# Layer 1 of a graph network: gathered rows added to the edge rows on VectorE ahead of the one-hot products

## Chip, cores and metric

The kernel runs on one core of a Trainium2 chip. The metric is the device time of one execution in microseconds (us), the median of several runs.

## The reference

There are 12,500 nodes with 128 features each and 212,500 edges, sorted by target node. Layer 0 sums weighted neighbours and applies one matrix; layer 1 sums, for each node, the rows of its neighbours and the rows of its edges, and puts the sum through a perceptron. All is float32.

```python
def _L0_gnn_ref(x, row, col, edge_vals, W, b):
    gathered = edge_vals[:, None] * x[col]
    ax = jax.ops.segment_sum(gathered, row, num_segments=N_NODES)
    return ax @ W + b

def _L1_gnn_ref(h, e_ij, src, dst, W1, b1, W2, b2, gamma, beta):
    neigh = jax.ops.segment_sum(h[src], dst, num_segments=N)
    u_edge = jax.ops.segment_sum(e_ij, dst, num_segments=N)
    u = neigh + u_edge
    hid = jax.nn.relu(u @ W1 + b1)
    out = hid @ W2 + b2 + h
    ...   # layer norm with gamma and beta
x = _layernorm(x + _L0_gnn_ref(x, src, dst, edge_weight, L0_gnn_W, L0_gnn_b), axis=-1)
x = _layernorm(x + _L1_gnn_ref(x, edge_attr_128, src, dst, L1_gnn_W1, ...), axis=-1)
```

## The kernel before

The work has four stages, one after the other. `prepare` loads and splits the edge lists. `sort_edges` (until about 1410 us) brings the weighted rows of layer 0 into lines by source bucket; GpSimd writes them out with indirect DMAs (L757), beside VectorE instructions that build one-hot matrices. `bucket_norm` (until about 1960 us) finishes layer 0 and writes its result, `x1_rows`. `gather_edges` (L1321) is layer 1, and the only stage that the change touches.

`gather_edges` goes through 119 sets of 1,792 edges (14 tiles of 128). Sets are ordered by target node, and one set reaches a window of at most 128 nodes. For each set:

- SyncE loads the 1,792 edge rows into `attr` (896 KB, `load_attr`, L1468, through `load_set`, L1297).
- GpSimd gathers the rows of the source nodes into `rows` with indirect DMAs (L1520). In the 64 sets "by rows" it starts 14 of them, one for each tile, from `x1_rows` (L1537). In the 55 sets "by lines" it starts 4, each of 128 lines of four rows, from `x1_lines` (L1533). ScalarE makes the indices three sets ahead (`indices`, L1664). `rows` has four buffers.
- VectorE makes the one-hot matrix `hot` (target node of each edge against the window) one set ahead, in two halves (`heat`, L1758), and for a set by lines also `slot_hot` for the 16 slots of the gathered lines (`line_heat`, L1769).
- TensorE sums in PSUM (`ps_sum`): `attrs` (L1588) multiplies 14 tiles of edge rows by `hot`, `others` (L1600) multiplies the gathered rows by `hot` (14 tiles) or `slot_hot` (16 slots).
- VectorE adds the sum to `ut`, the table of all nodes in SBUF (`add`, L1818).

Sets 0 to 51 go by rows, since the lines are not there yet: in sets 0 to 49 the kernel also makes them. TensorE spreads positions (`spread`, L1546), VectorE compares them (`line_nodes`, L1776), TensorE multiplies (`fill`, L1558), ScalarE copies the result (`keep`, L1679), SyncE stores it (`store_lines`, L1478) and loads the next `own_rows` (`load_rows`, L1471). Sets 52 to 99 are mixed: every fourth goes by rows, the other three by lines (`place_of`, L1406). Sets 100 to 118 go by lines. From set 24 on, one bucket of 128 nodes beside each set goes through the perceptron (`hidden`, L1571; `output`, L1579; on VectorE `first_part`, `second_part`, `third_part`, L1797 to L1816; its input rows `own` come by `load_own`, L1475).

The order on each engine is written out by hand, in a function `one(step, ...)` for each: SyncE L1487, GpSimd L1521, TensorE L1615, ScalarE L1705, VectorE L1829. Every engine works strictly in this order. On VectorE a step makes `hot` for the next set and ends with the `add` of its own set. On SyncE a step first waits for `attr_used`, which TensorE raises after the 14 products of `attrs`, and loads the edge rows two sets ahead; then come `own`, the stores and `own_rows`. The last set is not full: its rows come in four DMAs, and SyncE waits for all of them (L1317). GpSimd waits for its indices and for `used`, which TensorE raises when a set is finished; `used` starts at 4, so it can be four sets ahead.

In this stage `iota`, the normalized row `unit` and the values `val` lie in a PSUM bank, `own_bank` (L1353 to L1355).

Of the kernel before, what the change touches and what calls it, by code (L numbers as in the profile page):

```python
# [7 lines left out]
ALU = mybir.AluOpType  # L8
# [3 lines left out]
P = 128  # L12
# [1308 lines left out]
def gather_edges(nc, s, kept, x1_rows, x1_lines, edge_attr, ut, out):  # L1321
# [6 lines left out]
    with ExitStack() as ctx:  # L1328
        sb, ps, sem = allocator(nc, ctx, kept.signals)
        index = sb("r_index", [P, 4, SLOTS], I32)  # L1330
        rows = sb("r_rows", [P, 4, SLOTS, P])
        attr = sb("r_attr", [P, 2, TILES * P])
        hot = sb("r_hot", [P, 2, TILES, P])
# [27 lines left out]
        index_ready = sem("r_index_ready")  # L1361
        lines_bounded = sem("r_lines_bounded")
        rows_gathered = [sem(f"r_rows_gathered{i}") for i in range(4)]
        attr_loaded = [sem(f"r_attr_loaded{i}") for i in range(2)]
        lots_loaded = sem("r_lots_loaded")
        attr_used = sem("r_attr_used")
        halves_ready = sem("r_halves_ready")
# [64 lines left out]
        def steps(one):  # L1432
# [10 lines left out]
            def run(engine):  # L1443
                full = pairs // 4 * 4
                rounds(engine, 0, s.lag, False, True)
                single(s.lag, s.lag + 4, True)
                rounds(engine, s.lag + 4, full, True, True)
                single(full, ALONE + 4, True)
                rounds(engine, ALONE + 4, ALL - 4, True, False)
                single(ALL - 4, ALL, False)  # L1450
                rounds(engine, ALL, s.sets // 4 * 4, True, False)
                single(s.sets // 4 * 4, s.sets, False)
            return run
# [13 lines left out]
        def _(sp):  # L1467
            def load_attr(n, u):  # L1468
                load_set(sp, s, edge_attr, attr[:, u], n, attr_loaded[u], lots_loaded)

# [16 lines left out]
            def one(step, mlp, late, made):  # L1487
                n, q = step[0:2]
                if has(n + 2):
                    sp.wait_ge(attr_used, n + 1)  # L1490
                    passed(sp, kept)
                    load_attr(n + 2, q % 2)
                if mlp:
# [13 lines left out]
            load_attr(1, 1)  # L1507
            load_own(0, 0)
            sp.wait_ge(bare_set, 1)
            sp.dma_start(x1_lines[s.buckets * ROOM:s.buckets * ROOM + 1, :], bare[:]).then_inc(bare_stored, 16)  # L1510
# [31 lines left out]
        def _(pe):  # L1542
# [44 lines left out]

            def attrs(n, q, j, low, high):  # L1588
                u = q % 2
                if low == 0:  # L1590
                    pe.wait_ge(attr_loaded[u], j * 32 + (q // 2 * 16 + 16))

                    pe.wait_ge(sums_added, n + 1)
                    pe.wait_ge(hot_ready, n + 1)
                for t in range(low, high):
                    done = pe.matmul(ps_sum[u][:, 0:P], attr[:, u, t * P:(t + 1) * P], hot[:, u, t, :], start=t == 0, stop=False)  # L1596
                if high == TILES:
                    done.then_inc(attr_used, 1)

            def others(step, low, high):  # L1600
                n, q = step[0:2]
                u = q % 2
                at, lines = place_of(step)
                count = SLOTS if lines else TILES
                if low == 0:
                    if lines:
                        pe.wait_ge(slot_hot_ready, at - (DIRECT - 1))
                    pe.wait_ge(rows_gathered[q], landed(step))
                for t in range(low, min(high, count)):
                    done = pe.matmul(ps_sum[u][:, 0:P], rows[:, q, t, :], (slot_hot if lines else hot)[:, u, t, :],  # L1610
                                     start=False, stop=t == count - 1)
                if high >= count:
                    done.then_inc(used, 1)

            def one(step, mlp, late, made):  # L1615
# [6 lines left out]
                def make(at):  # L1622
# [3 lines left out]
                    if 0 < at <= len(todo):  # L1626
                        k, u, i, part = todo[at - 1]
                        fill(k, u, i, part, n)
                attrs(n, q, j, 0, 4)
                make_first(todo)  # L1630
                attrs(n, q, j, 4, 9)
                if mlp:
                    hidden(i)
                attrs(n, q, j, 9, TILES)
                make(1)
# [117 lines left out]
        def _(dve):  # L1753
# [15 lines left out]
            def line_heat(step):  # L1769
# [4 lines left out]
                                  at.unsqueeze(2).to_broadcast([P, SLOTS, P]), ALU.is_equal).then_inc(slot_hot_ready, 1)  # L1774

            def line_nodes(k, u, part):  # L1776
                t = tile(k, part)
                h = at_of(u, part)
                dve.wait_ge(at_spread, t + 1)
                dve.wait_ge(lines_made, t + 1)  # L1780
                dve.tensor_scalar(at_hot[:, h, :], ps_at[h][:], node_of[:], None, ALU.is_equal).then_inc(at_hot_ready, 1)  # L1781
# [47 lines left out]
            def one(step, mlp, late, made):  # L1829
# [27 lines left out]
                if late:  # L1857
                    third_part(i - 1)
                add(step)
            dve.tensor_copy(iota, kept.iota[:]).then_inc(iota_ready, 1)  # L1860
# [6 lines left out]
            dve.memset(bare[:], 0.0).then_inc(bare_set, 1)  # L1867
            dve.tensor_scalar(kept.lines[:], kept.lines[:], float(s.buckets * ROOM), None, ALU.min).then_inc(lines_bounded, 1)
            steps(one)(dve)
            for i in range(beside_sets - 1, s.buckets):  # L1870
# [489 lines left out]
```

## Time and profile before

| | us |
|---|---|
| median of 3 runs | 3539.09 (3536.04 to 3545.64) |
| profiled execution, its own time | 3537.78 |
| its span, first to last instruction | 3536.0 |

| engine | busy us | share |
|---|---|---|
| TensorE (PE) | 3033.8 | 86% |
| VectorE (DVE) | 2456.8 | 69% |
| GpSimd (POOL) | 2025.3 | 57% |
| ScalarE (ACT) | 1396.5 | 39% |

The mean granted TensorE clock is 0.935. These shares are averages over four stages with different limits. A row of the view by line says for a group of instructions how often it ran, its mean duration, and what ended the idle time of its engine ahead of it; "issue" is time in which nothing in the profile was waited for. A row of the timeline gives the start, the duration, engine, line, operation, names and shapes, and in brackets the idle time ahead of it and its releaser. PE is the matmul itself, PEld its weight load. One `pe.matmul` in the code is two PE instructions here.

### The profile page before, as it was taken

Reading aid. Unit: us, or ns where it says so; the run is one execution under the profiler, and the core shown is the slowest. Engines: PE = TensorE matmul, PEld = TensorE weight load, DVE = VectorE, ACT = ScalarE, POOL = GpSimd, SP = SyncE. Lnnn points to the kernel's source line nnn. Section 1 sums busy time; section 2 is a strip of 40 time slices with the busy share of each in tenths; the row PEclk is TensorE's granted clock in tenths of the full one; section 3 lists DMA queues with packets and bytes.
Section 4 is the critical chain, followed back from the end, with each engine's and each line's share of the span. In section 5 each row is a group of like instructions: output and inputs, shape, how many; then the busy total and the mean of one; then the engine's idle time right before and its main releaser. Section 6 shows DMA issues by size and latency. Waiting matters only on the chain. (4 is left out here: it accounts for less than half of the span.)

```text
span 3536.0 us, 85019 instructions
## 1 busy us (share of the span) xinstructions
PE 3033.8 (86%) x27502; PEld 2921.3 (83%) x27502; DVE 2456.8 (69%) x4899; ACT 1396.5 (39%) x4298; POOL 2025.3 (57%) x1852
## 2 busy tenths in 40 slices
PE   3888888888888886899999688889999979999997
PEld 3788888878788876888888687878898879999996
DVE  5788888888888886677777333335555547878885
ACT  2566666666666665222222122223333312222221
POOL 2666666666666665222124577777777777676540
PEclk9788888898998899999999899999999989999998
DMA  9333333333333323888888466666666657676762
GB/s 351 146 151 148 147 149 151 148 151 145 151 148 145 116 103 118 270 282 280 274 276 261 146 206 196 210 192 217 209 215 212 209 170 237 224 236 230 238 228 84
DMA packets 334000, 686.77 MB, mean 194 GB/s; under 512 B 42260, under 2 KB 120980, under 8 KB 333910
## 3 DMA queue, kind: packets, MB, share of 16 engines
q1 hardware_dynamic: 206248, 420.58, 34.0%
q0 software_dynamic: 84352, 245.17, 21.0%
q10 hardware_dynamic: 43310, 19.90, 2.0%
q8 instruction: 47, 0.77, 0.1%
q14 instruction: 43, 0.35, 0.0%
HBM read 388.30 MB, written 297.18 MB: 194 GB/s over the span
## 5 line engine op out<-in xcount | busy, mean ns | idle before, releaser
L1537 POOL DMA_INDIRECT r_rows<-x_rows,r_index x896 | 848.0, 946 | 320.8 <-issue 273.3
L830 PE MATMUL a_ps_rows<-a_window,a_at_hot 128*128 128x128 f32 x3808 | 608.6, 310 | 190.3 <-DVE a_at_hot L1037 184.9
L830 PEld LDWEIGHTS a_ps_rows<-a_window,a_at_hot 128*128 128x128 f32 x3808 | 535.0, 217 | 212.0 <-issue 145.1
L757 POOL DMA_INDIRECT lines<-a_rows,a_target x476 | 505.8, 1063 | 341.6 <-ACT a_rows L917 263.6
L917 ACT ACTIVATE a_rows<-a_ps_rows,a_weight 128x128 f32<-128x128 f32 x1904 | 545.1, 371 | 307.0 <-PE a_ps_rows L830 302.6
L1199 PE MATMUL b_ps_ax<-b_hot,b_part 128*128 128x128 f32 x3920 | 463.8, 278 | 45.2 <-DVE b_hot L1264 44.4
L1199 PEld LDWEIGHTS b_ps_ax<-b_hot,b_part 128*128 128x128 f32 x3920 | 447.9, 193 | 57.4 <-DVE b_hot L1264 31.6
L1781 DVE TENSOR_SCALAR r_at_hot<-r_ps_at,r_node_of 128x512 f32<-128x512 f32 x295 | 221.4, 750 | 367.2 <-PE r_ps_at L1554 347.9
L1596 PE MATMUL r_ps_sum<-r_hot,r_attr 128*128 128x128 f32 x3332 | 422.4, 278 | 26.6 <-SPq L1318 13.4
L701 POOL TENSOR_TENSOR a_picked<-a_hot,a_own_rank 128x1372 f32<-128x1372 bf16 x119 | 322.6, 2711 | 189.4 <-DVE a_picked L965 184.7
L1596 PEld LDWEIGHTS r_ps_sum<-r_hot,r_attr 128*128 128x128 f32 x3332 | 397.4, 194 | 26.9 <-SPq L1318 13.6
L1684 ACT ACTIVATE r_stage<-r_ps_lines 128x512 f32<-128x512 f32 x295 | 176.2, 597 | 591.7 <-PE r_ps_lines L1567 582.6
L1567 PE MATMUL r_ps_lines<-r_own_rows,r_at_hot 128*128 128x128 f32 x2360 | 338.1, 287 | 38.0 <-ACT r_stage L1684 32.7
L1037 DVE TENSOR_SCALAR a_at_hot<-a_ps_at,a_node_of 128x512 f32<-128x512 f32 x476 | 344.8, 745 | 31.8 <-PE a_ps_at L819 28.2
L1249 POOL TENSOR_TENSOR b_xin<-b_xin,b_all 128x128 f32<-128x128 f32 x98 | 118.4, 1208 | 412.5 <-DMA b_xin<-x_dram 412.5
L1567 PEld LDWEIGHTS r_ps_lines<-r_own_rows,r_at_hot 128*128 128x128 f32 x2360 | 293.7, 196 | 54.5 <-issue 53.0
L1610 PE MATMUL r_ps_sum<-r_hot,r_rows 128*128 128x128 f32 x1792 | 258.2, 290 | 88.8 <-DMA r_rows<-x_rows,r_index 88.3
L996 DVE TENSOR_REDUCE a_place<-a_picked 128x14 f32<-128x1568 f32 x119 | 212.5, 1786 | 172.4 <-POOL a_picked L701 172.4
L1610 PEld LDWEIGHTS r_ps_sum<-r_hot,r_rows 128*128 128x128 f32 x1792 | 232.5, 203 | 99.0 <-DMA r_rows<-x_rows,r_index 96.8
L1264 DVE TENSOR_TENSOR b_hot<-b_low,b_part 128x2560 f32<-128x2560 f32 x98 | 277.2, 2829 | 22.7 <-DMA b_part<-lines 15.4
L1533 POOL DMA_INDIRECT r_rows<-x_lines,r_index x220 | 208.4, 947 | 143.3 <-ACT r_index L1669 83.0
L1765 DVE TENSOR_TENSOR r_hot<-r_own_bank,srel 128x896 f32<-128x896 f32 x238 | 257.7, 1083 | 1.9 <-issue 0.3
(175 smaller groups left out, 4789.4 us busy)
## 6 DMA issues: line engine op xcount, KB each, us to landing
b_part<-lines SPq DMA_DIRECT2D x98, 1320.0 KB, 7.8
r_attr<-edge_attr_dram SPq DMA_DIRECT2D x118, 896.0 KB
x_lines<-r_stage SPq DMA_DIRECT2D x98, 768.0 KB
x_lines<-empty_line SPq DMA_DIRECT2D x98, 512.0 KB
lines<-empty_line SPq DMA_DIRECT2D x6, 4224.0 KB, 30.6
r_rows<-x_rows,r_index POOLq DMA_INDIRECT x896
a_window<-x_dram SPq DMA_DIRECT2D x119, 64.0 KB, 1.8
lines<-a_rows,a_target POOLq DMA_INDIRECT x476
```

Of the source, the lines that this page charges most:

```text
L701: pool.tensor_tensor(picked[:, :, 0:B], hot[:, u], own_rank[:, u, :].unsqueeze(1).to_broadcast([P, TILES, B]), ALU.mult).then_inc(picked_r ...
L757: pool.indirect_dma_start(lines, bass.IndirectOffsetOnAxis(target[:, q, g:g + 1], 0), rows[:, q, g, :], None)\
L830: done = pe.matmul(ps_rows[g % 2][:, r * P:(r + 1) * P], at_hot[:, g, r * P:(r + 1) * P], window[:, q, :], start=True, stop=True)
L917: act.activation(rows[:, q, g, r * P:(r + 1) * P], ps_rows[g % 2][:, r * P:(r + 1) * P], ACT.Copy, scale=weight[:, q % 2, c:c + 1]).then_i ...
L1037: dve.tensor_scalar(at_hot[:, g, :], ps_at[g % 2][:], node_of[:], None, ALU.is_equal).then_inc(at_hot_ready, 1)
L1199: done = pe.matmul(ps_ax[u][:, 0:P], part[:, q, i, r * P:(r + 1) * P], hot[:, u, i, r, :], start=(i, r) == (0, 0), stop=(i, r) == (RUNS - ...
L1264: dve.tensor_tensor(hot[:, u], low[:].unsqueeze(1).unsqueeze(1).to_broadcast([P, RUNS, RUN, P]), part[:, q, :, RUN * P:RUN * P + RUN].unsq ...
L1537: pool.indirect_dma_start(rows[:, q, t, :], None, x1_rows, bass.IndirectOffsetOnAxis(index[:, q, t:t + 1], 0)).then_inc(rows_gathered[q], 16)
L1567: done = pe.matmul(ps_lines[:, r * P:(r + 1) * P], at_hot[:, h, r * P:(r + 1) * P], own_rows[:, u, :], start=True, stop=True)
L1596: done = pe.matmul(ps_sum[u][:, 0:P], attr[:, u, t * P:(t + 1) * P], hot[:, u, t, :], start=t == 0, stop=False)
L1610: done = pe.matmul(ps_sum[u][:, 0:P], rows[:, q, t, :], (slot_hot if lines else hot)[:, u, t, :], start=False, stop=t == count - 1)
L1765: done = dve.tensor_tensor(hot[:, u, low:high, :], iota.unsqueeze(1).to_broadcast([P, high - low, P]), at.unsqueeze(2).to_broadcast([P, hi ...
```

## The change

In the 64 sets by rows, VectorE adds the 14 gathered tiles to the 14 tiles of edge rows in SBUF, in one instruction of 128x1792 elements, in place (`join`), and TensorE makes the 14 products with `hot` once, on the sums; `others` does nothing in these sets. The join of set n+1 stands on VectorE at the end of step n, ahead of `add`. TensorE waits for it, with the new semaphore `rows_joined`, ahead of the first product of the set. `attr` has four buffers in place of two: sets 0 to 3 are loaded at the start, and set n+4 is loaded when set n is finished (`used`), which replaces `attr_used`. The last rounds are unrolled four sets earlier.

```diff
-        attr = sb("r_attr", [P, 2, TILES * P])
+        attr = sb("r_attr", [P, 4, TILES * P])
...
+        rows_joined = sem("r_rows_joined")
...
-        attr_loaded = [sem(f"r_attr_loaded{i}") for i in range(2)]
+        attr_loaded = [sem(f"r_attr_loaded{i}") for i in range(4)]
...
-        attr_used = sem("r_attr_used")
...
-                rounds(engine, ALL, s.sets // 4 * 4, True, False)
-                single(s.sets // 4 * 4, s.sets, False)
+                rounds(engine, ALL, s.sets // 4 * 4 - 4, True, False)
+                single(s.sets // 4 * 4 - 4, s.sets, False)
...
 # SyncE, one()
-                if has(n + 2):
-                    sp.wait_ge(attr_used, n + 1)
+                if has(n + 4):
+                    sp.wait_ge(used, n + 5)
                     passed(sp, kept)
-                    load_attr(n + 2, q % 2)
+                    load_attr(n + 4, q)
...
             load_own(0, 0)
+            load_attr(2, 2)
+            load_attr(3, 3)
...
 # TensorE
-            def attrs(n, q, j, low, high):
+            def attrs(step, low, high):
+                n, q, j = step[0:3]
                 u = q % 2
+                lines = place_of(step)[1]
                 if low == 0:
-                    pe.wait_ge(attr_loaded[u], j * 32 + (q // 2 * 16 + 16))
+                    pe.wait_ge(attr_loaded[q], j * 16 + 16)
 
                     pe.wait_ge(sums_added, n + 1)
                     pe.wait_ge(hot_ready, n + 1)
+                    if not lines:
+                        pe.wait_ge(rows_joined, place_of(step)[0] + 1)
                 for t in range(low, high):
-                    done = pe.matmul(ps_sum[u][:, 0:P], attr[:, u, t * P:(t + 1) * P], hot[:, u, t, :], start=t == 0, stop=False)
-                if high == TILES:
-                    done.then_inc(attr_used, 1)
+                    done = pe.matmul(ps_sum[u][:, 0:P], attr[:, q, t * P:(t + 1) * P], hot[:, u, t, :],
+                                     start=t == 0, stop=not lines and t == TILES - 1)
+                if high == TILES and not lines:
+                    done.then_inc(used, 1)
 
             def others(step, low, high):
                 n, q = step[0:2]
                 u = q % 2
                 at, lines = place_of(step)
-                count = SLOTS if lines else TILES
+                if not lines:
+                    return
...
 # VectorE
+            def join(step):
+                q, j = step[1:3]
+                dve.wait_ge(rows_gathered[q], landed(step))
+                passed(dve, kept)
+                dve.wait_ge(attr_loaded[q], j * 16 + 16)
+                passed(dve, kept)
+                dve.tensor_tensor(attr[:, q, :], attr[:, q, :], rows[:, q, 0:TILES, :].rearrange("p t f -> p (t f)"), ALU.add)\
+                    .then_inc(rows_joined, 1)
...
                 if late:
                     third_part(i - 1)
+                if has(n + 1) and not place_of(ahead(step, 1))[1]:
+                    join(ahead(step, 1))
                 add(step)
...
+            join((0, 0, 0, 0))
             steps(one)(dve)
```

## Rows read from the trace of the kernel before

**Rows 1.** Busy time by stretch: us, then each engine's busy us (instructions), clock, DMA.
```profile
2450.00:2850.00 400.00, 374.89 (x3343) 357.06 (x3344) 225.39 (x487) 125.40 (x342) 302.58 (x320) 1.00 0.67 211
2930.00:3290.00 360.00, 360.00 (x3088) 350.34 (x3088) 285.69 (x633) 77.63 (x280) 250.18 (x266) 1.00 0.70 233
```
**Rows 2.** The gather line L1537 from 1960 to 2880 us: durations min/median/max, idle before.
```profile
L1537 POOL DMA_INDIRECT r_rows<-x_rows,r_index x732: 941/947/1632, 1964.2 to 2879.0; - x183
...
  issue: 222.9, 731
```
**Rows 3.** Timeline of TensorE: the first edge products of sets 34 and 35.
```profile
2575.53 1.06 PE L1596 MATMUL r_ps_sum<-r_hot,r_attr 128*128 128x128 f32 x8
...
2592.39 1.06 PE L1596 MATMUL r_ps_sum<-r_hot,r_attr 128*128 128x128 f32 x8
```
**Rows 4.** The chain of waits: set 52's gathered rows, then starts of sets 53, 54, 56, 57, 60.
```profile
2894.08 3.64 PE r_ps_sum L1610 x16
...
2900.57 2.01 PE r_ps_sum L1596 x18
...
2909.66 2.01 PE r_ps_sum L1596 x18
...
2927.85 2.01 PE r_ps_sum L1596 x18
...
2936.50 2.01 PE r_ps_sum L1596 x18
...
2963.78 1.23 PE r_ps_sum L1596 x11
```
**Rows 5.** VectorE's groups of `gather_edges`: count, busy us, mean ns of one, idle before.
```profile
L1765 DVE TENSOR_TENSOR r_hot<-r_own_bank,srel 128x896 f32<-128x896 f32 x238 | 257.7, 1083 | 1.9 <-issue 0.3
...
L1773 DVE TENSOR_TENSOR r_slot_hot<-r_own_bank,rel_slots 128x2048 f32<-128x2048 f32 x55 | 125.4, 2279 | 0.0
```
**Rows 6.** Timeline of VectorE: the additions to `ut` of sets 65, 66 and 67.
```profile
3018.39 0.29 DVE L1827 TENSOR_TENSOR ut<-ut,r_ps_sum 128x128 f32 x1 [0.79 <-issue]
...
3027.43 0.29 DVE L1827 TENSOR_TENSOR ut<-ut,r_ps_sum 128x128 f32 x1 [0.73 <-issue]
...
3035.89 0.29 DVE L1827 TENSOR_TENSOR ut<-ut,r_ps_sum 128x128 f32 x1 [2.46 <-PE r_ps_sum L1610]
```
**Rows 7.** Timeline of the first stage: VectorE instructions with two SBUF inputs, and GpSimd's starts.
```profile
601.94 0.96 POOL L757 DMA_INDIRECT lines<-a_rows,a_target  x1 [0.30 <-issue]
...
602.75 1.08 DVE L1007 TENSOR_TENSOR a_row_hot<-a_row_of,a_row 128x1792 bf16<-128x1792 bf16 x1
...
604.49 0.74 DVE L1016 TENSOR_TENSOR a_sent<-a_col_hot,a_wide_values 128x1120 bf16<-128x1120 bf16 x1
604.96 1.11 POOL L757 DMA_INDIRECT lines<-a_rows,a_target  x1 [2.06 <-ACT a_rows L917]
...
614.00 1.08 DVE L1007 TENSOR_TENSOR a_row_hot<-a_row_of,a_row 128x1792 bf16<-128x1792 bf16 x1
614.24 1.67 POOL L757 DMA_INDIRECT lines<-a_rows,a_target  x1 [0.30 <-issue]
```
**Rows 8.** Timeline: last gather starts of sets 14 and 52, and TensorE after waiting for them.
```profile
2226.29 0.94 POOL L1537 DMA_INDIRECT r_rows<-x_rows,r_index  x1 [0.30 <-issue]
...
2230.80 0.38 PE L1610 MATMUL r_ps_sum<-r_hot,r_rows 128*128 128x128 f32 x1 [2.72 <-DMA r_rows<-x_rows,r_index]
...
2891.54 0.95 POOL L1537 DMA_INDIRECT r_rows<-x_rows,r_index  x1 [0.30 <-issue]
...
2894.08 1.22 PE L1610 MATMUL r_ps_sum<-r_hot,r_rows 128*128 128x128 f32 x4 [6.78 <-DMA r_rows<-x_rows,r_index]
```
**Rows 9.** Timeline at the end: set 118's edge rows, TensorE's next product, VectorE's wait for `own`.
```profile
3472.75 1.24 SPq L1315 DMA_DIRECT2D r_attr<-edge_attr_dram  x4
...
3500.20 4.21 PE L1596 MATMUL r_ps_sum<-r_hot,r_attr 128*128 128x128 f32 x18 [13.38 <-SPq L1318]
...
3502.11 0.30 DVE L1800 TENSOR_TENSOR r_own_bank<-r_ps_out,r_own 128x128 f32<-128x128 f32 x1 [14.76 <-DMA r_own<-x_rows]
```

More of the change, by code:

```diff
@@ L1467, in _, with load_attr @@
         def _(sp):
-            def load_attr(n, u):
-                load_set(sp, s, edge_attr, attr[:, u], n, attr_loaded[u], lots_loaded)
+            def load_attr(n, q):
+                load_set(sp, s, edge_attr, attr[:, q], n, attr_loaded[q], lots_loaded)
             def load_rows(k, u):
@@ L1603, in others @@
                 at, lines = place_of(step)
-                count = SLOTS if lines else TILES
+                if not lines:
+                    return
                 if low == 0:
-                    if lines:
-                        pe.wait_ge(slot_hot_ready, at - (DIRECT - 1))
+                    pe.wait_ge(slot_hot_ready, at - (DIRECT - 1))
                     pe.wait_ge(rows_gathered[q], landed(step))
[L1609 to L1612, printed above, removed]
+                for t in range(low, high):
+                    done = pe.matmul(ps_sum[u][:, 0:P], rows[:, q, t, :], slot_hot[:, u, t, :],
+                                     start=False, stop=t == SLOTS - 1)
+                if high == SLOTS:
                     done.then_inc(used, 1)
@@ L1628, in make @@
                         fill(k, u, i, part, n)
-                attrs(n, q, j, 0, 4)
+                attrs(step, 0, 4)
                 make_first(todo)
-                attrs(n, q, j, 4, 9)
+                attrs(step, 4, 9)
                 if mlp:
                     hidden(i)
-                attrs(n, q, j, 9, TILES)
+                attrs(step, 9, TILES)
                 make(1)
```

## The prediction

> **What bounds the kernel now.** Only the last stage, `gather_edges`, is changed, so I first cut the span into stretches and read the busy time of each engine. From 2450 to 2850 us GpSimd starts 320 gathers in 400 us, and from 2930 to 3290 us TensorE is busy all the time [rows 1]. "Busy" hides the first of these: GpSimd's 302.6 us are three quarters of that stretch. The gather line itself says more. Up to 2880 us its 732 gathers follow one another with an idle of 0.30 us each, put down to "issue", that is, to nothing that it waited for [rows 2]. (2879.0 - 1964.2 - 0.7) / 731 gives one start every 1.2505 us; the 0.7 us is the one long issue of 1632 ns. So a set gathered by rows costs GpSimd 14 x 1.2505 = 17.51 us, and sets 0 to 52 take what GpSimd takes. What TensorE does beside it is shorter: set 34, with lines to make and a perceptron, runs from 2575.53 to 2592.39, 16.86 us [rows 3].
>
> The chain of waits changes hands when set 52's rows land. From then on it is TensorE without a gap: 9.09 us for a set gathered by lines (2900.57 to 2909.66), 8.65 for one by rows (2927.85 to 2936.50), 35.93 for four (2927.85 to 2963.78) [rows 4]. GpSimd needs 14 + 3 x 4 = 26 starts for those four sets, 32.51 us.
>
> **What the change removes.** Each call of `pe.matmul` here is two PE instructions, 28 for 14 tiles. 18 of them take 2.01 us [rows 4], 0.1117 us each at a granted clock of 1.00 (2.4 GHz). So 14 calls are 3.13 us of TensorE, in 64 sets. In sets 0 to 51 that is worth nothing: GpSimd's starts cover it, and if that cover were gone it would be at most 3.13 us a set. In the mix a round of four falls from 35.93 to 32.80 us of TensorE.
>
> **What it adds to VectorE.** One `tensor_tensor` of 128x1792 f32. The nearest rows are 1083 ns at 896 elements and 2279 ns at 2048 [rows 5]; the line through them gives 2.01 us. Both have one input in PSUM; with two from SBUF I take 2.03, and 2.07 with the semaphore. Its time on VectorE: in the mix, from one addition to `ut` to the next is 9.04 us with 0.73 idle, 8.31 of work; in the step ahead of a set by rows 8.46 with 2.46 idle, 6.00 of work [rows 6]. The join goes into the latter: 8.07. A round is 3 x 8.31 + 8.07 = 33.0 us, just above TensorE's 32.80.
>
> **What it adds to GpSimd's path.** This is the term that decides. The new instruction is the only large one of VectorE in this stage that reads both inputs from SBUF (iota, the unit row and the sums lie in PSUM). The first stage has such instructions beside GpSimd's indirect DMAs. A start of 0.96 us is the undisturbed one, also when `a_row_hot` begins 0.81 us after it. But `a_row_hot` running from 614.00 to 615.08 turned the start of 614.24 into 1.67 us, and `a_sent`, up to 605.23, that of 604.96 into 1.11 us [rows 7]. Both fit one rule: the start ends 0.83 us after the VectorE instruction does, so the delay is (end of the instruction - start) - 0.13: 0.71 and 0.14 against 0.71 and 0.15 measured. The join lasts longer than the distance of two starts, so some start always falls into it. If it begins p after the last start, the next is held 2.03 - (1.25 - p) - 0.13 = 0.65 + p. p is 0 to 1.25: the ends are 0.65 and 1.90 us. A join begins when its rows have landed. TensorE saw them 4.51 us after the last start in set 14 and 2.54 in set 52 [rows 8], which give p = 0.76 and 0.04; over the 38 sets in which TensorE stood for rows, set 52 the last of them, the mean of 0.65 + p is 1.29. I take **1.28 us a join**. Nothing covers it: GpSimd has no slack in sets 0 to 51.
>
> The page "SBUF — State Buffer" of the Trainium skill, section "Who interferes with whom", says that a VectorE instruction with two SBUF inputs contends with a GpSimd instruction that reads SBUF; by that sentence the index read of each gather is what waits, and this trace agrees with its 0.71 us; the sum would be the one below. The same section infers that `tensor_tensor` leaves descriptor generation alone, as that needs the write interface; by that one the term is zero, and the time that of rival 1.
>
> **What it moves.** Edge rows are loaded four sets ahead, when set n is finished, no longer two ahead in the middle of set n. SyncE is in order: behind that wait now stand the load of `own` and the stores of lines made in set n with the loads of `own_rows`; ScalarE's next copies and TensorE's next line products wait for those. They come some us later and then compete with 896 KB of edge rows. In sets 0 to 49 GpSimd's longer period covers that: nothing. TensorE's edge products now wait for the join, but VectorE does it ahead of its addition, where it stood idle for TensorE.
>
> At the end, set 118's edge rows (four DMAs, SyncE standing until all land) were started at 3472.75 and TensorE stood 13.38 us for them until 3500.20; the next `own` landed at 3502.11 [rows 9]. Now they are started when set 114 is finished, about 13 us earlier, so TensorE would find them. But SyncE stands 27 us as before, and behind it is the `own` of bucket 91, which VectorE needs ahead of set 117's hot matrix. On the old clock set 117 ended at 3500.20 - 13.38 = 3486.8, so set 114 at 3486.8 - 3 x 9.09 = 3459.5; + 27.4 for the load is 3487, + 2 for `own` 3489, + 5 for VectorE up to the hot matrix (an estimate, within its 6.00 of work a step) 3494, + 9.09 for set 117 3503, against 3500.2. I take +2 us; the ends are -13 (the wait simply goes) and +5.
>
> **The sum**, against the profiled execution's own 3537.8 us (span 3536.0; the median of the runs is 3539.1, 1.3 above it):
> - sets 0 to 51: 52 x 1.28 = +66.6
> - set 52: from landing it took 2900.57 - 2894.08 = 6.49. Now join 2.07, 8.65 - 3.13 = 5.52 of products, and the first 16 at half clock, as now (3.64 in place of 1.79): 9.44, so +2.9. Shift +69.5.
> - sets 56 to 96, ten rounds: GpSimd 32.51 + 1.28 = 33.8 a round, above VectorE's 33.0 and TensorE's 32.8. Set 56's last start is at 2891.54 + 66.6 + 1.28 + 32.5 = 2991.9, it lands at 2994.5; + 338 + 2.07 = 3334.6 for TensorE's start of set 96, which was 2927.85 + 359.3 = 3287.2. Shift +47.4.
> - set 96's own products -3.1, sets 97 to 117 none, end +2.
> Together +46: **3584 us**. A tenth of a us per join is 6.2 us of the whole.
>
> **Rivals.**
> 1. The join doesn't hold gathers (f32 against the first stage's bf16, or indices are fetched otherwise here). Then sets 0 to 51 cost what they did and the mix takes VectorE's 33.0 a round: start of set 56 at 2927.85 + 2.9 = 2930.8, of set 96 at 3260.8 against 3287.2, -26.4; -3.1, +2: -27, **3510**. Faster; it decides from a delay below 0.52 us a join (27 / 52). For it: no gather of this stage was held by VectorE's PSUM instructions. Against: the held starts of the first stage [rows 7], whose sizes fit to some 0.01 us. Chance 0.13. (It is what the inference on `tensor_tensor` in "SBUF — State Buffer" of the Trainium skill, section "Who interferes with whom", would give.)
> 2. Delay as forecast, but in sets 24 to 49 TensorE's and VectorE's chain becomes longer than 18.8 us: late `own_rows`, the join no longer in idle time, products at half clock after each stand. At 20.5 us: 26 x 1.7 = 44, of which sets 50 and 51, without lines to make and so at VectorE's 8.3 us, win back 2 x (18.8 - 8.3) = 21: +23, **3607**. For it: 16.86 was near 17.51 already. Against: 3.1 us of products are gone. Chance 0.12.
> 3. Joins begin just behind a start, as by set 52's landing: 0.69 a join. 36 for sets 0 to 51, 33.2 a round: +9, **3547**. Chance 0.08.
> The forecast has 0.62, and 0.05 is for what I don't see.
>
> **Numbers.** The forecast alone, with 1.28 ± 0.3 a join, is 3565 to 3603. The range 3545 to 3612 adds rivals 2 and 3 and leaves out rival 1. A measurement here tells 0.3% (11 us) from no change. Slower by more: forecast, rival 2, half of 3 and most of the rest, 0.82; the same 0.05; faster 0.13.
>
> **What would show it.** GpSimd's gather line: median still 947 ns, but some 64 starts near 1.6 to 2.9 us, mean near 1.04, and 18.8 us for a set. The join near 2.0 us. The step to the mix about 66 us later. In the mix, rounds of 33.8 us and TensorE waiting for the join. At the end TensorE standing ahead of set 117 in place of 118. The prediction is wrong if the gather line has no long starts, if sets 0 to 51 stay at 17.5 us each, or if TensorE's sets there, and not GpSimd's, set the pace.

## The result, and the profile after

The changed kernel takes **3613.77 us** (median of 4 runs, 3605.59 to 3614.32) against 3541.84 us before on the same chip: ratio 1.0199, 95% interval 1.0178 to 1.0221. The forecast was 3584 and the upper end of the range 3612, so the time is slower, as forecast, and lies 1.8 us above the range. The profiled execution took 3614.14 us (span 3612.4), 76.4 us more than that of before. Cut at the starts of five instructions, its time went here:

| stretch (us) | before | after | difference | forecast |
|---|---|---|---|---|
| first instruction to the first gather | 1964.2 | 1973.4 | +9.2 | 0 |
| to set 52's last gather start | 927.35 | 987.52 | +60.2 | +66.6 |
| to set 52's addition to `ut` | 9.26 | 13.67 | +4.4 | +2.9 |
| mix, to set 96's addition | 395.27 | 392.98 | -2.3 | -25.2 |
| sets 97 to 118, to the last addition | 216.01 | 223.44 | +7.4 | +2 with the next |
| to the end of the span | 23.9 | 21.4 | -2.5 | |

The first stretch is code that the change doesn't touch. In the profiled executions of the twelve experiments it took 1967.0 to 1973.7 us, 1969.8 in the mean, and only before's took less. So some 6 of the 9.2 us are a low execution of before, and the rest is in the same spread.

**The gathers.** The gather line (L1539, the same line as in [rows 2]), count, durations min/median/max, then its idle time and who waited:

```profile
L1539 POOL DMA_INDIRECT r_rows<-x_rows,r_index x896: 942/947/2799, 1973.4 to 3350.4; - x180
...
  issue: 272.1, 881
...
  DVE r_attr L1789: 167.9, 46
```

Median and idle per start (272.1 / 881 = 0.31 us) are those of before; the longest start is 2.8 us. Two joins as the timeline has them, VectorE first, then GpSimd:

```profile
2161.24 2.02 DVE L1789 TENSOR_TENSOR r_attr<-r_attr,r_rows 128x1792 f32<-128x1792 f32 x1 [3.56 <-DMA r_rows<-x_rows,r_index]
...
2181.23 2.03 DVE L1789 TENSOR_TENSOR r_attr<-r_attr,r_rows 128x1792 f32<-128x1792 f32 x1 [3.20 <-DMA r_rows<-x_rows,r_index]
```
```profile
2160.32 0.95 POOL L1539 DMA_INDIRECT r_rows<-x_rows,r_index  x1 [0.30 <-issue]
2161.57 2.51 POOL L1539 DMA_INDIRECT r_rows<-x_rows,r_index  x1 [0.30 <-ACT r_index L1678]
2164.39 0.94 POOL L1539 DMA_INDIRECT r_rows<-x_rows,r_index  x1 [0.30 <-issue]
...
2181.89 2.18 POOL L1539 DMA_INDIRECT r_rows<-x_rows,r_index  x1 [0.30 <-ACT r_index L1678]
```

By the prediction's rule the start of 2161.57 is held 2161.24 + 2.02 - 2161.57 - 0.13 = 1.56 us, and it took 2.51 - 0.95 = 1.56. That of 2181.89 is held 1.24, measured 1.23. Each of the 64 joins has exactly one long start beside it, no start is long without one, and the rule gives all 64 to 0.01 us. The 52 ahead of set 52's last start hold GpSimd for 60.5 us together, measured as the start's duration less 0.947 us, and that is the +60.2 of the table. In busy time by stretch, as in [rows 1], TensorE falls from 375 to 305 us of 400 and from 360 to 339 us of 360:

```profile
2450.00:2850.00 400.00, 304.52 (x2537) 281.86 (x2534) 247.77 (x468) 120.44 (x321) 308.48 (x301) 0.96 0.63 198
3000.00:3360.00 360.00, 339.14 (x2827) 323.62 (x2827) 306.70 (x644) 77.81 (x281) 259.37 (x264) 1.00 0.70 232
```

**The mix.** VectorE's additions, as in [rows 6]:

```profile
3109.11 0.29 DVE L1843 TENSOR_TENSOR ut<-ut,r_ps_sum 128x128 f32 x1 [0.32 <-PE r_ps_sum L1617]
...
3118.60 0.29 DVE L1843 TENSOR_TENSOR ut<-ut,r_ps_sum 128x128 f32 x1 [0.81 <-issue]
...
3154.29 0.29 DVE L1843 TENSOR_TENSOR ut<-ut,r_ps_sum 128x128 f32 x1 [0.81 <-issue]
```

From 3118.60 to 3154.29 a round takes 35.69 us; it was 35.93 and was forecast at 33.8. Waits from 3020 to 3360 us, nine and a half rounds (total us, times, longest), VectorE's and then TensorE's:

```profile
DVE ut L1843 <- issue: 22.2, 29, 0.8
DVE r_both L1804 <- DVE r_stats L1801: 8.8, 58, 0.2
DVE ut L1843 <- PE r_ps_sum L1617: 3.0, 10, 0.3
```
```profile
PE r_ps_hid L1577 <- DVE ut L1843: 14.1, 9, 1.6
PE r_ps_sum L1602 <- DVE r_hot L1772: 3.5, 9, 0.4
```

TensorE now waits for VectorE, 1.6 us once a round for `ut` and 0.4 for `hot`. VectorE waits for TensorE 3.0 us in all; in the kernel before it did so for 2.46 us once a round [rows 6]. What it has beside that is 22.2 us of "issue" ahead of `add`, 29 times 0.77 us.

**The end**, as in [rows 9]; from SyncE, VectorE and TensorE:

```profile
3529.99 1.23 SPq L1315 DMA_DIRECT2D r_attr<-edge_attr_dram  x4
...
3563.82 0.30 DVE L1816 TENSOR_TENSOR r_own_bank<-r_ps_out,r_own 128x128 f32<-128x128 f32 x1 [24.31 <-DMA r_own<-x_rows]
...
3566.20 2.08 PE L1587 MATMUL r_ps_out<-w_sb,r_hid 128*128 128x128 f32 x8 [21.40 <-ACT r_hid L1700]
```

The stand has moved from TensorE's edge rows to VectorE's `own`, and is longer: SyncE starts its next `own` at 3561.90, 31.9 us after 3529.99.

### The profile page after: what moved, and what is told of

It reads as the page before. It is cut to its first block and busy times, and to the rows that moved or that the text cites. A ratio compares the mean times of both kernels' runs of the same rounds, so it can differ in the third digit from the quotient of the medians.

```text
span 3612.4 us, 81642 instructions
## 1 busy us (share of the span) xinstructions
PE 2898.5 (80%) x25710; PEld 2764.6 (77%) x25710; DVE 2574.9 (71%) x4963; ACT 1398.2 (39%) x4298; POOL 2086.7 (58%) x1852
## 5 line engine op out<-in xcount | busy, mean ns | idle before, releaser
L1539 POOL DMA_INDIRECT r_rows<-x_rows,r_index x896 | 908.2, 1014 | 317.0 <-issue 272.1
L1602 PE MATMUL r_ps_sum<-r_hot,r_attr 128*128 128x128 f32 x3332 | 481.9, 302 | 171.7 <-DVE r_attr L1789 167.7
L1602 PEld LDWEIGHTS r_ps_sum<-r_hot,r_attr 128*128 128x128 f32 x3332 | 449.8, 215 | 182.7 <-issue 181.0
L1569 PEld LDWEIGHTS r_ps_lines<-r_own_rows,r_at_hot 128*128 128x128 f32 x2360 | 285.9, 191 | 179.4 <-issue 179.4
L1249 POOL TENSOR_TENSOR b_xin<-b_xin,b_all 128x128 f32<-128x128 f32 x98 | 106.5, 1087 | 424.6 <-DMA b_xin<-x_dram 424.6
L1535 POOL DMA_INDIRECT r_rows<-x_lines,r_index x220 | 220.2, 1001 | 140.7 <-ACT r_index L1676 77.7
L1789 DVE TENSOR_TENSOR r_attr<-r_attr,r_rows 128x1792 f32<-128x1792 f32 x64 | 129.8, 2028 | 168.3 <-DMA r_rows<-x_rows,r_index 167.9
L1617 PE MATMUL r_ps_sum<-r_slot_hot,r_rows 128*128 128x128 f32 x1760 | 221.7, 279 | 0.0
```

Source lines behind the costliest of these rows:

```text
L1539: pool.indirect_dma_start(rows[:, q, t, :], None, x1_rows, bass.IndirectOffsetOnAxis(index[:, q, t:t + 1], 0)).then_inc(rows_gathered[q], 16)
L1569: done = pe.matmul(ps_lines[:, r * P:(r + 1) * P], at_hot[:, h, r * P:(r + 1) * P], own_rows[:, u, :], start=True, stop=True)
L1602: done = pe.matmul(ps_sum[u][:, 0:P], attr[:, q, t * P:(t + 1) * P], hot[:, u, t, :], start=t == 0, stop=not lines and t == TILES - 1)
L1617: done = pe.matmul(ps_sum[u][:, 0:P], rows[:, q, t, :], slot_hot[:, u, t, :], start=False, stop=t == SLOTS - 1)
```

## The experiments

Each kernel was profiled once and timed beside the kernel before, on three chips; the kernel before took 3541.2 to 3543.8 us there, so medians of different rows can be compared to about 3 us. One table first, of the profiled executions, cut as above (us); "median" is of all runs, and "ratio" is the time against before, with its 95% interval.

| kernel | first gather | sets 0-52 | set 52 | mix | 97-118 | rest | median | ratio |
|---|---|---|---|---|---|---|---|---|
| before | 1964.2 | 927.3 | 9.3 | 395.3 | 216.0 | 23.9 | 3541.84 | 1 |
| after | 1973.4 | 987.5 | 13.7 | 393.0 | 223.4 | 21.4 | 3613.77 | 1.0199 (1.0178 to 1.0221) |
| e1_one_input | 1969.3 | 925.5 | 13.6 | 393.0 | 222.9 | 21.1 | 3549.92 | 1.0033 (1.0021 to 1.0046) |
| e2_early_add | 1968.8 | 986.6 | 11.9 | 384.3 | 225.7 | 20.4 | 3602.49 | 1.0182 (1.0165 to 1.0199) |
| e3_last_free | 1968.5 | 988.5 | 13.6 | 393.0 | 222.4 | 24.2 | 3611.69 | 1.0208 (1.0190 to 1.0226) |
| e4_buffers_only | 1973.7 | 1070.1 | 25.1 | 395.3 | 224.6 | 24.4 | 3701.41 | 1.0450 (1.0427 to 1.0474) |
| e5_lots_split | 1968.7 | 991.1 | 13.6 | 392.2 | 198.9 | 21.4 | 3588.01 | 1.0135 (1.0118 to 1.0152) |
| e6_early_register | 1968.9 | 981.3 | 12.9 | 385.6 | 223.6 | 24.4 | 3597.78 | 1.0152 (1.0135 to 1.0169) |
| e7_four_pieces | 1970.5 | 938.4 | 13.5 | 392.2 | 222.0 | 21.4 | 3561.44 | 1.0056 (1.0040 to 1.0073) |
| e8_buffers_on_edge | 1967.0 | 925.1 | 9.7 | 395.3 | 221.1 | 21.3 | 3542.57 | 1.0010 (1.0000 to 1.0019) |
| e9_before_lots | 1969.3 | 925.5 | 10.7 | 395.3 | 200.1 | 24.1 | 3526.78 | 0.9948 (0.9934 to 0.9962) |
| e10_buffers_lots | 1971.0 | 925.3 | 10.0 | 395.3 | 200.1 | 24.3 | 3526.48 | 0.9951 (0.9937 to 0.9964) |
| e11_mix_join | 1970.9 | 926.7 | 13.2 | 393.3 | 198.9 | 21.1 | 3524.84 | 0.9948 (0.9934 to 0.9962) |
| e12_mix_join_early | 1970.5 | 925.3 | 11.5 | 382.8 | 200.8 | 22.6 | 3514.70 | 0.9917 (0.9903 to 0.9931) |

### Is it the second SBUF input that holds the gathers?

e1 gives the join its second input from PSUM. The gathered rows are then left out of the sums.

```diff
-                dve.tensor_tensor(attr[:, q, :], attr[:, q, :], rows[:, q, 0:TILES, :].rearrange("p t f -> p (t f)"), ALU.add)\
+                at = attr[:, q, :].rearrange("p (t f) -> p t f", f=P)
+                dve.tensor_tensor(at, at, iota.unsqueeze(1).to_broadcast([P, TILES, P]), ALU.add)\
                     .then_inc(rows_joined, 1)
```

> VectorE's join keeps its place, its waits and its 1,792 elements, but its second input is the iota row in PSUM in place of the gathered rows in SBUF; so the gathered rows are left out of the sums. Theory (two SBUF inputs hold a gather's start): none of the 896 starts is long, set 52's last gather starts 927 us after the first (as before, 987.5 with the change), the mix stays at 35.7 us a round, and the whole is some 60 us under the changed kernel, about 3553. Rival (the waits and the later stores slow sets 0 to 51, not the ports): the starts may be short, but set 52's last gather still starts near 987 us and the whole stays near 3613.

Its join and its gather line:

```profile
L1790 DVE TENSOR_TENSOR r_attr<-r_attr,r_own_bank x64: 2009/2022/2023, 1988.6 to 3290.3; 128x1792 f32<-128x1792 f32 x64
```
```profile
L1539 POOL DMA_INDIRECT r_rows<-x_rows,r_index x896: 938/944/1284, 1969.3 to 3283.8; - x180
```

The join takes the same 2.02 us, at the same place, and no start is held by it: sets 0 to 52 are back at 925.5 us. That is the whole of the 60 us. This join doesn't read the buffer of the gathered rows any more either; but the held starts of [rows 7] stand beside instructions that read other tiles, so it is the second SBUF input and not that buffer. The mix keeps its 393.0, so held gathers don't set the mix.

e7 cuts the join into instructions of 4, 4, 4 and 2 tiles.

```diff
-                dve.tensor_tensor(attr[:, q, :], attr[:, q, :], rows[:, q, 0:TILES, :].rearrange("p t f -> p (t f)"), ALU.add)\
-                    .then_inc(rows_joined, 1)
+                for low in range(0, TILES, 4):
+                    high = min(low + 4, TILES)
+                    at = attr[:, q, low * P:high * P]
+                    done = dve.tensor_tensor(at, at, rows[:, q, low:high, :].rearrange("p t f -> p (t f)"), ALU.add)
+                done.then_inc(rows_joined, 1)
```

> The join is made in pieces of 4, 4, 4 and 2 tiles in place of one instruction. Theory of the lock (a gather's start waits for the end of the one VectorE instruction that runs when it reads its index): a piece takes about 0.6 us, so a start is held at most about 0.5 us by it and some fall into no piece; per join 0.3 to 0.4 us in place of 1.13, sets 0 to 52 some 40 us shorter, the whole about 3573. Rival (what counts is the whole time for which VectorE reads two inputs from SBUF, as the next piece takes the port at once): sets 0 to 52 still 60 us above the kernel before, the whole 3612 or somewhat above for three more instructions a set.

The longest start falls from 2799 to 1467 ns. A join of four pieces beside two starts, VectorE and GpSimd:

```profile
2417.27 2.27 DVE L1792 TENSOR_TENSOR r_attr<-r_attr,r_rows 128x512 f32<-128x512 f32 x4 [3.20 <-DMA r_rows<-x_rows,r_index]
```
```profile
2417.32 1.46 POOL L1539 DMA_INDIRECT r_rows<-x_rows,r_index  x1 [0.30 <-issue]
2419.09 0.94 POOL L1539 DMA_INDIRECT r_rows<-x_rows,r_index  x1 [0.30 <-issue]
```

The pieces read SBUF for longer than the one instruction (2.27 us against 2.02), yet the starts of sets 0 to 51 are held 12.7 us together in place of 60.5, 0.24 a join, and in 12 of the 52 joins none is held. A start waits for the end of the piece that runs, and goes ahead between pieces. The expectation (0.3 to 0.4) was on the right side and too careful; the rival, total reading time, falls.

### Where does the mix's gain stay?

Two theories: the order of VectorE's step makes TensorE late (e2), or VectorE is simply full, with its register load counted (e6). That load (`value_load`) reads from SBUF the place in `ut` to which the sum is added, and the profile doesn't count it as busy. e2 puts `add` ahead of the lines' hot matrix in the step of a set by rows:

```diff
+                soon = has(n + 1) and place_of(ahead(step, 1))[1] and not place_of(step)[1]
+                if soon:
+                    add(step)
                 if has(n + 1) and place_of(ahead(step, 1))[1]:
                     line_heat(ahead(step, 1))
...
-                add(step)
+                if not soon:
+                    add(step)
```

> In the mix, in the step of a set by rows, VectorE adds its sum to ut ahead of making slot_hot for the next set, not behind it. Theory (a round is VectorE's step of the set by rows, 9.5 us, in series with TensorE's three sets by lines, because the perceptron of the next set waits for that addition): TensorE's 1.58 us wait at the first perceptron product goes, a round falls from 35.69 to about 33.5 to 34 us, eleven rounds, some 20 us off the whole, about 3593. Rival (VectorE is simply full, or held gathers set the round): a round stays within 0.3 us of 35.7 and so does the whole.

> VectorE loads the register for its addition to ut before the third part of the hot matrix and the join, in place of right ahead of the addition. Theory (the 0.73 us of idle put down to issue ahead of each addition is VectorE's own time and VectorE is full in the mix): the idle of 0.73 falls to about 0.1 or moves elsewhere under other work, a round of four sets falls from 35.7 us to 33 to 33.5, ten rounds give 22 us, whole about 3591. Rival (the round is set by the order in which TensorE and VectorE wait for each other, or the load costs the same wherever it stands): the round stays within 0.3 us of 35.7, the whole at 3610 to 3614.

e6 takes the `value_load` of `kept.first` out of `add` and makes it earlier, as `first_of`:

```diff
+            def first_of(step):
+                return dve.value_load(kept.first[0:1, bass.ds(place_of(step)[0], 1)], min_val=0, max_val=s.nodes - WIN)
...
                 make(5)
+                first = first_of(step)
                 if late:
                     third_part(i - 1)
...
-                add(step)
+                add(step, first)
```

Each gains less than was expected. e2's round is 34.99 us and e6's 34.96, in place of 35.69, where 33 to 34 had been named. In e6 the idle ahead of `add` is gone or has turned into a wait for TensorE:

```profile
3086.95 0.29 DVE L1845 TENSOR_TENSOR ut<-ut,r_ps_sum 128x128 f32 x1 [0.69 <-PE r_ps_sum L1617]
...
3096.04 0.29 DVE L1845 TENSOR_TENSOR ut<-ut,r_ps_sum 128x128 f32 x1 [0.99 <-PE r_ps_sum L1617]
...
3104.79 0.29 DVE L1845 TENSOR_TENSOR ut<-ut,r_ps_sum 128x128 f32 x1
```

So the 0.77 us belongs to the register load, as the theory has it, and a load made earlier, behind other instructions, leaves no idle time. But that gives 0.73 a round and not 3 x 0.77: from 3020 to 3360 us VectorE now waits for TensorE 15.5 us in all and TensorE for VectorE 13.6. Neither edit alone settles it; e12, below, has both.

### What stands at the end?

e3 lets SyncE go on past the last set's rows, so that `own` is started at once; TensorE waits for the rows itself.

```diff
-    sp.wait_ge(lots_loaded, 16 * len(lots))
-    sp.sem_inc(loaded, 16)
...
-                    pe.wait_ge(attr_loaded[q], j * 16 + 16)
+                    if isinstance(n, int) and n == s.sets - 1:
+                        pe.wait_ge(lots_loaded, 64)
+                    else:
+                        pe.wait_ge(attr_loaded[q], j * 16 + 16)
```

> SyncE no longer stands until the last set's four loads have landed; TensorE waits for them itself. Theory (the 24.3 us in which VectorE waited for own, and TensorE for VectorE, come from SyncE's stand): the wait for own goes; TensorE runs sets 116 and 117 and then waits some 14 us for the loads alone. Set 118 begins about 20 us earlier; 3594. Rival (the loads themselves are what everything waits for): within 3 us of the changed kernel.

```profile
3525.92 1.23 SPq L1315 DMA_DIRECT2D r_attr<-edge_attr_dram  x4
3527.26 34.34 SPq L1473 DMA_DIRECT2D r_own<-x_rows  x3
```
```profile
3557.72 0.30 DVE L1816 TENSOR_TENSOR r_own_bank<-r_ps_out,r_own 128x128 f32<-128x128 f32 x1 [22.28 <-DMA r_own<-x_rows]
```

`own` is started at 3527.26, 1.3 us behind the edge rows, and lands 30 us later all the same, so the time stays where the rival had it. The wait is in the transfer, not in SyncE. In the changed kernel the DMAs do almost nothing in that stand (the last two numbers are the share of 16 DMA engines and GB/s):

```profile
3540.00:3560.00 20.00, 4.80 (x43) 4.61 (x42) 0.00 (x0) 0.00 (x0) 0.00 (x0) 0.71 0.08 34
```

The share of 0.08 is 1.3 engines of 16. Of the four DMAs of the last set, the two large ones have 74 and 53 partitions. e5 sends 64, 10, 48 and 5 instead.

```diff
-    lots = [(out[0:whole, :], last[0:whole * TILES, :].rearrange("(p k) f -> p (k f)", k=TILES))]
+    even = whole // 16 * 16
+    lots = [(out[low:high, :], last[low * TILES:high * TILES, :].rearrange("(p k) f -> p (k f)", k=TILES))
+            for low, high in ((0, even), (even, whole)) if low < high]
...
-    if filled < P:
-        lots += [(out[filled:P, :], other[filled:P, :])]
+    even = -(-filled // 16) * 16
+    lots += [(out[low:high, :], other[low:high, :]) for low, high in ((filled, even), (even, P)) if low < high]
```

> The last set's edge rows go in six DMAs in place of four: 64 and 48 partitions (multiples of 16) apart from the remaining 10 and 5. Theory (a DMA of 74 or 53 partitions is moved by very few of the 16 DMA engines, and the load of bucket 91's own rows queues behind it): SyncE stands some 5 to 10 us in place of 31.9 for these rows, VectorE's wait of 24.3 us for the own rows goes, and the whole is about 22 us below the changed kernel, some 3590. Rival (something else holds the load, such as the rows themselves being slow to come from memory): the stand stays near 30 us and the time stays at 3612.

```profile
3527.99 2.39 SPq L1317 DMA_DIRECT2D r_attr<-edge_attr_dram  x6
3536.70 0.92 SPq L1478 DMA_DIRECT2D r_own<-x_rows  x2
```

SyncE is through after 8.7 us in place of 31.9, for the same bytes, and sets 97 to 118 take 198.9 us in place of 223.4. e9 does the same to the kernel before, which has two buffers:

> The kernel before with nothing changed but the last set's edge rows in six DMAs (64, 10, 48 and 5 partitions and the two single ones) in place of four. Theory (a DMA whose partitions are no multiple of 16 is moved at the rate of very few DMA engines): TensorE's stand of 13.4 us ahead of set 118 goes, and the wait for own rows behind it: 13 to 20 us faster, 3520 to 3528. Rival (the gain of 22 to 26 us in the changed kernel came from its four buffers): within 3 us of 3541.

It gains 15.9 us in the same stretch, 216.0 to 200.1. The page "DMA: Bandwidth & Descriptors" of the Trainium skill, section "Why a DMA increments its semaphore by 16 and not by 1", says that a DMA goes to the largest number of engines up to 16 that divides its outermost size. By that rule 74 partitions go to 2 engines, 53 to 1, and 64 and 48 to 16; this trace agrees, with 8.7 us against 31.9 and the 0.08 above.

### What do four buffers and their load order cost?

e4 is the kernel before with four buffers and SyncE's wait for the finished set, as the change has it; e8 has four buffers, with the wait on `attr_used`; e10 is e8 with e5's six DMAs. The diff is e4's against before; in e8 the line with `attr_used` stays.

```diff
-        attr = sb("r_attr", [P, 2, TILES * P])
+        attr = sb("r_attr", [P, 4, TILES * P])
...
                 if has(n + 4):
-                    sp.wait_ge(attr_used, n + 1)
+                    sp.wait_ge(used, n + 5)
                     passed(sp, kept)
                     load_attr(n + 4, q)
```

> The kernel before with four buffers for edge rows, loaded four sets ahead when a set is finished; no join, 28 products as before. Theory (the join costs, not the loads): sets 0 to 51 within 3 us of before, the mix at 35.93 us a round, the end 3 to 8 us longer by SyncE's earlier and longer stand; 3540 to 3550. Rival (the later stores and own_rows behind the used wait slow sets 0 to 51): set 52's last gather starts over 940 us after the first, in place of 927, and the whole is above 3555.

> The kernel before with four buffers of edge rows, loaded four sets ahead when the edge products of set n are made (not when set n is finished), and without the join. Theory (what cost 160 us in the kernel with the buffers alone was SyncE's wait until the set's end, with stores and loads of made lines queued behind it): within 3 us of the kernel before up to set 96, and at the end TensorE's stand for set 118's rows of 13.4 us goes or turns into a stand for own rows ahead of set 117: whole 3530 to 3548. Rival (loads four sets ahead themselves delay the lines' loads): over 3560.

> The kernel with four buffers loaded at the edge products (no join), and the last set's edge rows in six DMAs. Theory: the last 22 sets take 199 us as in the changed kernel with six DMAs, in place of 221: 3519 to 3522, no better than two buffers with six DMAs. Rival: four buffers are worth something of their own, over 5 us less than two buffers with six DMAs.

e4 takes 160 us more than before, where I had expected 3540 to 3550 us and named the cause as the rival; 143 of them are in sets 0 to 52. TensorE's waits from 1960 to 2960 us begin with:

```profile
PE r_ps_lines L1568 <- DMA r_own_rows<-x_rows: 168.2, 45, 5.5
```

and the chain of waits shows why, once a set (SyncE's starts, then the load):

```profile
2299.97 0.33 SPq L1301
...
2301.32 6.70 DMA r_own_rows<-x_rows
```

`own_rows` are 64 KB, but started at the set's end, 1.35 us behind 896 KB of edge rows (and behind a store of lines, as in the kernel before), they take 6.7 us, and TensorE needs them at once. e8 starts the same loads when the edge products are made and is back at 925.1 us and a ratio of 1.0010. So four buffers cost nothing, and the wait at the set's end costs 160 us. The changed kernel doesn't pay them (e1, with the same loads, is at 925.5 us): in its sets by rows `used` is raised right after the edge products, in the middle of the step, and the trace has the store and `own_rows` 5.8 and 6.4 us behind the edge rows:

```profile
2410.60 0.33 SPq L1301 DMA_DIRECT2D r_attr<-edge_attr_dram  x1
2416.38 0.41 SPq L1484 DMA_DIRECT2D x_lines<-r_stage  x1
2417.03 0.33 SPq L1473 DMA_DIRECT2D r_own_rows<-x_rows  x1
```

e10 equals e9: four buffers are worth nothing either.

### Does a version beat both?

e11 is e10 with the join in the twelve sets by rows of the mix alone. e12 adds both edits to VectorE's order, e2's and e6's (`first_of` and `soon` in the diff are its own).

```diff
+        def joined(step):
+            n, q, j, region = step
+            return (n if isinstance(n, int) else region) >= ALONE and not place_of(step)[1]
...
+                first = first_of(step)
+                soon = joined(step)
+                if soon:
+                    add(step, first)
...
+                if has(n + 1) and joined(ahead(step, 1)):
+                    join(ahead(step, 1))
+                if not soon:
+                    add(step, first)
```

> As the one before, and the join in the twelve sets by rows of the mix alone (52 to 96); sets 0 to 51 make 28 products each as in the kernel before. Theory (the 52 held gathers of sets 0 to 51 are what made the change slower; in the mix the join is worth 0.2 us a round): sets 0 to 51 take 925 to 928 us as before, set 52 +4, ten rounds 357 in place of 359.3, the whole within 3 us of the kernel without any join, 3516 to 3522. Rival (something else than held gathers lengthened sets 0 to 51, such as the join's effect on TensorE's and VectorE's chain only): over 3535.

> As the one before, and in every step VectorE loads the register for the addition early, and in the step of a set by rows of the mix it adds to ut ahead of the lines' hot matrix. Theory (VectorE's own time, register loads among it, sets the mix with the join): rounds of 34.2 to 35.0 us in place of 35.7, ten of them 7 to 15 us: the whole 3502 to 3512. GpSimd's 33.7 a round is the floor. Rival (the two edits take from the same wait, or the step becomes bound by TensorE's wait for ut): rounds stay at 35.0 or above, whole 3509 or more.

e11's sets 0 to 52 take 926.7 us, so the 52 joins there were the loss; its whole can't be told from that of the kernel without any join (3524.84 against 3526.48). e12 is **3514.70 us, ratio 0.9917**, 99 us below the changed kernel and 10 below e11. Six of its ten rounds from set 56 to set 96 take 34.16 to 34.20 us, where e2's and e6's took 34.99 and 34.96, so the two edits add up. Two take 36.4 and 36.7, and the mean of the ten is 34.8, against 35.6 in e11. "Issue" ahead of `add` is gone:

```profile
DVE ut L1859 <- PE r_ps_sum L1631: 12.0, 13, 1.1
...
DVE r_attr L1803 <- DMA r_rows<-x_rows,r_index: 6.4, 2, 3.3
```

Twice in 340 us the join waits for gathered rows, which the prediction had for every round; these are the two long rounds. Each follows an idle of GpSimd of 2.06 us put down to "issue" (GpSimd, then VectorE):

```profile
3087.01 0.94 POOL L1552 DMA_INDIRECT r_rows<-x_rows,r_index  x1 [2.06 <-issue]
```
```profile
3107.18 2.02 DVE L1803 TENSOR_TENSOR r_attr<-r_attr,r_rows 128x1792 f32<-128x1792 f32 x1 [3.06 <-DMA r_rows<-x_rows,r_index]
```

The changed kernel has the same idle of 2.06 us at 3158.49, and its round stays at 35.69. There GpSimd stands 2.6 us a round for ScalarE's indices and can catch up in that time; in e12 it stands 1.2. 3514.7 is over the 3502 to 3512 that I had named. I had counted from 3516 to 3522 for e11, which came out at 3524.8; the 10 us below e11 lie in the 7 to 15 that were expected.

## Why the prediction was right and wrong

- **Held gathers, sets 0 to 51: mechanism right, size 6 us off.** 60.5 us for 52 joins is 1.16 each, in place of 1.28. The rule from two instructions of the first stage held in 64 of 64 joins; the mean of p was off, which I had from the sets in which TensorE stood for rows. Rival 1 fell with the 64 long starts and with e1, rival 3 with 1.16 against 0.69. The sentence of "SBUF — State Buffer" of the Trainium skill, section "Who interferes with whom", that two SBUF inputs contend with a GpSimd instruction that reads SBUF, agrees with e1 (925.5 us against 987.5). Its inference that `tensor_tensor` leaves descriptor generation alone does not hold for these indirect DMAs: a start took up to 2.80 us.
- **TensorE's and VectorE's chain in sets 24 to 49 (rival 2)** did not set the pace: held starts alone account for the 60.2 us, and without them (e1) the sets are back at 925.5.
- **Set 52:** +4.4 for +2.9.
- **The mix is the step that failed.** I said "9.04 us with 0.73 idle, 8.31 of work" of a VectorE step, from the 0.73 and 0.79 of "issue" in [rows 6]. That idle is the load of the register that `add` needs (e6), so it is no slack into which the join could go. I also took one step of 9.04 for all three. Had I taken the whole round, 35.93, less only what VectorE waits for TensorE in it, 2.46 [rows 6], I would have had 33.5 of its own and with the join's 2.07 a round of 35.5, against 35.69 measured. So VectorE set the round, and not GpSimd with the 33.8 of the sum. With both of VectorE's edits (e12) six rounds in ten take about 34.17, 0.4 above that 33.8. The step cost 22.9 of the 30.1 us by which the sum missed the profiled execution; the rest is +9.2, +2.9 and +1.5 for the first stretch, the end and set 52, and -6.4 for the held gathers.
- **TensorE's 3.13 us a set** are worth nothing in sets 0 to 51, as forecast. In a round of the mix TensorE's busy time falls from 35.93 to 33.62 us (3118.60 to 3154.29), 2.3 in place of 3.13, and the whole mix is 2.3 us of 395 shorter, as VectorE is full. Why 0.8 us of the 3.13 don't show in the busy time stays open.
- **The end:** the stand moved from set 118's edge rows to `own`, as forecast, and the two last stretches came to +4.9 for +2. I took the load's 27.4 us as given; it took 31.9, and is an artefact of how the last set is cut (e5, e9).
- **"What it moves" was partly wrong.** I had the loads wait for the finished set and GpSimd's longer period cover that. In sets by rows `used` is raised in the middle of the step, so there is no such wait; where there is one, it costs 160 us (e4). In sets 0 to 52 that is 2.7 us a set, and the 1.16 us by which GpSimd's period grew are less than half of it.
- **Unchanged stages:** +9.2, of which the sum knew nothing. Medians differ by 71.9 and not by 76.4 us.

What stays open: e12's round of 34.17 us is, on GpSimd, 26 starts (32.5), one of them held 0.8, and 0.9 more than the usual 0.30 of waiting for ScalarE's indices; no run shows what makes these late. Nor does one show what GpSimd's 2.06 us of "issue" are, and why the start of the first gather differs by up to 9 us between executions.

## What to carry to other kernels

Before you call an engine's "issue" idle slack, look for what it does there that the profile doesn't count: a register load of 0.7 us right ahead of an instruction stays when that engine becomes the bound, until the load is made earlier. Before moving adds to VectorE beside a GpSimd that starts gathers back to back, ask where both inputs lie: here one in PSUM cost nothing, two in SBUF held the gather that started in the instruction to its end, and smaller pieces cut that to a fifth. When a kernel's last, partial load is slow, look at its partition counts before you move it earlier.

## What was not expected of the hardware

- A VectorE instruction with two SBUF inputs of 2.03 us held exactly one indirect-DMA start in each of 64 joins, by the time from the start to the instruction's end, less 0.13 us; in four pieces with more reading time in all it held 0.24 us a join in place of 1.16.
- 127 partitions' rows in DMAs of 74 and 53 partitions took 31.9 us, with two single-partition ones beside them; the same bytes with 64, 10, 48 and 5 took 8.7 us. A 64 KB load started 1.3 us behind the slow ones landed 30 us later (e3).
- 64 KB of `own_rows`, started 1.35 us behind 896 KB of edge rows and behind a store of lines, took 6.7 us to land.
